# Third layer's attention in 8x8 squares: the rotary embedding's two sine products move from GpSimd to VectorE

**Profile.** One profiled execution on the slowest core, in us unless ns is written; L12 is line 12 of the kernel. 1 busy time (PEld: TensorE's weight loads), 2 busy tenths in 40 slices (PEclk: granted clock), 3 DMA queues, 4 the chain that ended last, 5 costly groups with the idle time before them and its releaser, 6 DMA issues. The chain is left out here.

```text
span 2676.1 us, 52309 instructions
## 1 busy us (share of the span) xinstructions
PE 2359.3 (88%) x19150; PEld 1099.8 (41%) x19151; DVE 2036.6 (76%) x2264; ACT 1444.8 (54%) x1917; POOL 339.6 (13%) x339
## 2 busy tenths in 40 slices
PE   4899879997799999999999999899728878875999
PEld 1344334444243343434434343345425557652333
DVE  7999677889799999999999999869412369537323
ACT  6332331310799998989898989323101168624101
POOL 4000000000000000000000000035140067418000
PEclk9999989998899999999999999989758969885999
DMA  5010102101500000000000000241414443152001
GB/s 204 0 22 27 48 4 52 50 1 26 121 10 14 15 10 11 10 11 10 11 10 11 10 10 10 87 169 33 160 55 163 172 145 102 65 157 58 0 1 63
DMA packets 86061, 143.00 MB, mean 53 GB/s; under 512 B 32322, under 2 KB 65986, under 8 KB 81730
## 3 DMA queue, kind: packets, MB, share of 16 engines
q1 hardware_dynamic: 77122, 110.39, 12.9%
q0 software_dynamic: 8704, 29.37, 3.5%
HBM read 87.30 MB, written 52.43 MB: 52 GB/s over the span
## 5 line engine op out<-in xcount | busy, mean ns | idle before, releaser
L1188 ACT ACTIVATE prob<-S 128x1024 f32<-128x1024 f32 x1024 | 951.2, 1065 | 84.4 <-PE S L1223 81.1
L1330 DVE TENSOR_TENSOR acc<-acc,prob 128x1024 f32<-128x1024 f32 x800 | 914.5, 1238 | 10.4 <-ACT prob L1188 10.4
L1223 PE MATMUL S<-Qst,Kst 128*32 128x512 f16 x8216 | 559.1, 382 | 39.4 <-DMA Qst<-q_parts 16.0
L1249 PE MATMUL PO<-prob,V 128*32 128x512 f32 x4096 | 551.9, 595 | 5.1 <-DVE X L1296 2.5
L1223 PEld LDWEIGHTS S<-Qst,Kst 128*32 128x32 f16 x8216 | 236.1, 97 | 468.2 <-issue 248.3
L435 PE MATMUL PT<-xflat,wreg 128*128 128x512 f16 x1440 | 317.9, 382 | 0.0
L843 DVE SCALAR_TENSOR_TENSOR X<-qpad,wd,X 128x1024 f32<-128x1024 f32 (+2 forms) x192 | 245.9, 1285 | 18.1 <-ACT X L540 11.9
L388 PE MATMUL PT<-xflat,wreg 128*128 128x512 f16 (+1 forms) x960 | 220.8, 390 | 23.5 <-ACT qpad L517 8.8
L435 PEld LDWEIGHTS PT<-xflat,wreg 128*128 128x128 f16 x1440 | 140.8, 98 | 181.7 <-issue 10.7
L1249 PEld LDWEIGHTS PO<-prob,V 128*32 128x32 f32 x4096 | 138.2, 110 | 108.8 <-issue 11.5
L2456 PE MATMUL bank<-B,w2s 128*64 128x512 f32 x720 | 154.7, 592 | 0.9 <-ACT A L2406 0.9
(11 more groups left out here) (272 smaller groups left out, 2595.0 us busy)
## 6 DMA issues: line engine op xcount, KB each, us to landing
qkv_by_expert<-qkvy SPq DMA_DIRECT2D x40, 384.0 KB, 2.6
Qst<-q_parts SPq DMA_DIRECT2D x68, 128.0 KB, 2.9
Kst<-k_parts SPq DMA_DIRECT2D x8, 1024.0 KB, 14.3
wreg<-L_conv_W_dram SPq DMA_DIRECT2D x2, 3200.0 KB, 26.6
qkvw<-qkv_w_dram SPq DMA_DIRECT2D x2, 3072.0 KB, 14.0
tokens_by_expert<-zeros SPq DMA_DIRECT2D x5, 1024.0 KB
attended_by_expert<-zeros SPq DMA_DIRECT2D x5, 1024.0 KB
qkvxs<-tokens_by_expert SPq DMA_DIRECT2D x40, 128.0 KB, 2.3
```

The lines of the kernel that those rows point to most:

```text
L1188: nc.scalar.activation(prob[:, k % PRING, :, :], S[:, k % RING, :, :], ACT.Exp, scale=SPLIT2).then_inc(exp_done, 1)
L1223: last = nc.tensor.matmul(S[r:r + HD, k % RING, hh, :], Kst[:, g * HG + h, m * P + r:m * P + r + HD], Qst[:, g, h, :], start=True, stop=True)
L1249: last = nc.tensor.matmul(PO[h * HD:(h + 1) * HD, :], V[:, m, (g * HG + h) * HD:(g * HG + h + 1) * HD], prob[:, u % PRING, h % 2, :], star ...
L1330: nc.vector.tensor_tensor(dst, a, prob[:, (g * UN + u) % PRING, :, :], ALU.add).then_inc(dve_add, 1)
```

**Starting point.**

- device time, median of 3 runs: 2670.4 us (2664.58 to 2672.42)
- the profiled execution: its time / its span: 2677.86 us / 2676.1 us
- TensorE / VectorE / ScalarE / GpSimd busy, share of the span: 88% / 76% / 54% / 13%
- mean granted TensorE clock, share of full speed: 0.934
- VectorE's first and last cosine product begin at: 2148.6 us / 2306.5 us

**Reference program.**

```python
def rotate(v, ang, bshape):
    p = v.reshape(*v.shape[:-1], -1, 2)
    c = jnp.cos(ang).reshape(bshape)
    s = jnp.sin(ang).reshape(bshape)
    o0 = p[..., 0] * c - p[..., 1] * s
    o1 = p[..., 0] * s + p[..., 1] * c
    return jnp.stack([o0, o1], axis=-1).reshape(v.shape)
...
q = _rope2(q.reshape(-1, WS, WS, HD)).reshape(B_, HEADS, N, HD)
k = _rope2(k.reshape(-1, WS, WS, HD)).reshape(B_, HEADS, N, HD)
attn = jax.nn.softmax(q * SCALE @ k.swapaxes(-2, -1), axis=-1)
out = (attn @ v).swapaxes(1, 2).reshape(B_, N, C)
```

**Patch.** VectorE computes the two half products of t2 itself, right behind the cosine product of the same pair. GpSimd keeps the gathers and the scatters, and no longer waits for the table of cosines and sines. Buffers, semaphore counts and everything else stay.

```diff
--- before.py
+++ after.py
@@ -2030,7 +2030,6 @@
             nc.gpsimd.memset(pb[:, :, :, :].rearrange("p b h n -> p (b h n)"), 0.0).then_inc(zeroed, 1)
             nc.gpsimd.memset(kT[:, :, :, :, :].rearrange("p b g h n -> p (b g h n)"), 0.0).then_inc(zeroed, 1)
             nc.gpsimd.memset(vx[:, :, :, HD:VW].rearrange("p b h o -> p (b h o)"), 1.0).then_inc(zeroed, 1)
-            pool.wait_ge(tab_in, 16)
 
             LATE = 1
 
@@ -2049,23 +2048,9 @@
                 nc.gpsimd.indirect_dma_start(out=Os, out_offset=bass.IndirectOffsetOnAxis(ap=pos[:, i:i + 1], axis=0),
                                              in_=ob[:, i % RING, :, :].rearrange("p h d -> p (h d)"), in_offset=None).then_inc(out_done[i % RING], 16)
 
-            def rotate(i):
-
-                pool.wait_ge(g_in[i % RING], 16 * (i // RING + 1))
-                if i >= 2:
-                    pool.wait_ge(r_ready, i - 1)
-                x = qkv[:, i % RING, 0:2 * C].rearrange("p (n two) -> p n two", two=2)
-                s = tab[:, 1, :].rearrange("p (n two) -> p n two", two=2)
-                o = t2[:, i % 2, :].rearrange("p (n two) -> p n two", two=2)
-                nc.gpsimd.tensor_tensor(o[:, :, 0], x[:, :, 1], s[:, :, 0], ALU.mult).then_inc(t2_done, 1)
-                nc.gpsimd.tensor_tensor(o[:, :, 1], x[:, :, 0], s[:, :, 1], ALU.mult).then_inc(t2_done, 1)
-
             for i in range(RING - 1):
                 gather(i)
-            rotate(0)
             for i in range(PAIRS + LAG + LATE):
-                if i + 1 < PAIRS:
-                    rotate(i + 1)
                 if RING - 1 <= i + RING - 1 < PAIRS:
                     gather(i + RING - 1)
                 if 0 <= i - LAG - LATE < PAIRS:
@@ -2078,6 +2063,13 @@
             def rope1(i, b, r):
                 dve.wait_ge(g_in[b], r * 16 + 16)
                 nc.vector.tensor_tensor(t1[:, b % 2, :], qkv[:, b, 0:2 * C], tab[:, 0, :], ALU.mult).then_inc(t1_done, 1)
+                x = qkv[:, b, 0:2 * C].rearrange("p (n two) -> p n two", two=2)
+                s = tab[:, 1, :].rearrange("p (n two) -> p n two", two=2)
+                o = t2[:, b % 2, :].rearrange("p (n two) -> p n two", two=2)
+                if again(i, 2):
+                    dve.wait_ge(r_ready, i - 1)
+                nc.vector.tensor_tensor(o[:, :, 0], x[:, :, 1], s[:, :, 0], ALU.mult).then_inc(t2_done, 1)
+                nc.vector.tensor_tensor(o[:, :, 1], x[:, :, 0], s[:, :, 1], ALU.mult).then_inc(t2_done, 1)
 
             def rope2(i, b, r):
                 dve.wait_ge(t1_done, i + 1)
```

**Estimate beforehand.** VectorE was taken to bound the steady part at about 5.2 us a pair; with TensorE and ScalarE then at 4.65, 0.55 us over some 25 pairs saves 14 us. Forecast 2656 us, range 2645 to 2668.

**After the run.** New time over old: 0.9944, so faster.

| | before | after |
|---|---|---|
| device time, median of 10 runs each | 2667.6 us (2659.05 to 2678.62) | 2653.2 us (2637.66 to 2659.05) |
| ratio | | 0.9944, 95% interval 0.9922 to 0.9967 |
| the profiled execution: its time / its span | 2677.86 / 2676.1 us | 2657.35 / 2655.6 us |
| VectorE's first cosine product begins at | 2148.6 us | 2153.8 us |
| the last scatter begins at | 2329.9 us | 2310.1 us |

The kernel is faster by 0.56%, 14.4 us between the medians. In the two profiled executions the stage is shorter by 25.0 us, more than the medians differ, and this is the first thing to explain. The stages behind take the same (346.2 and 345.5 us from the last scatter to the end of the span). The stage itself began 5.2 us later in the profiled execution after; no line ahead of it has changed.

A forecast was written before the change was run, and what follows sets the result against it.

The forecast's parts named there:

- The main cause: VectorE's cosine product and sum, GpSimd's sine products: the two engines slow each other; separated, 1.45 us a pair is saved.
- The reason given for the meeting: Cosine product (1.64 us average) and GpSimd's two sine products (0.85 us): the same gather releases them, so they run together.
- The terms of the sum: VectorE's pair: 1.45 us saved, 0.84 us back for two half products, ending at about 4.3 us, 0.6 less.
- The new limit: Steady pairs: TensorE and ScalarE, with 4.5 us or so of work, set the pitch, about 4.65 us with gaps.
- The step that failed: Steady part: VectorE is the limit at about 5.2 us a pair; 0.55 us saved over some 25 pairs, 14 us.
- The first pairs: From 2190 to 2210 us TensorE, at a granted clock of 0.66, sets the pace; these pairs gain little.

**Why the prediction was right, and where it was not.**

**The main cause.** VectorE's cosine product and rotary sum read two operands from SBUF, and were held while GpSimd's sine products ran: by about 2.0 us per pair in the steady part of the profiled execution of the kernel before, where the last 23 intervals between rotary sums average 5.31 us. The change takes GpSimd's products away. VectorE gets 0.84 us more work of its own, but its durations then add up to 4.22 us per pair without any holding, and the pairs come every 4.47 us, the pace of ScalarE. That it was the meeting and not the place of the work is shown twice. With the sine products left on GpSimd and only released one rotary sum later, the kernel took 2651.2 us, ratio 0.9924 (0.9898 to 0.995), which is the whole gain. And with unneeded products added on GpSimd that were made to run beside VectorE's, the changed kernel took 2677.2 us, ratio 1.0032 (1.0012 to 1.0052), at a granted clock of 0.91 to 1.00 in every stretch of 20 us from 2180 to 2300 us. As many products, shorter ones that mostly fell beside the maximum and the shift, gave 2655.7, and memsets of 1.9 us per pair gave 2647.0.

**The reason given for the meeting.** The prediction said that the products run together because the same gather releases them. In the steady part it is not the gather: GpSimd's products began right behind its scatter (at 2241.53 us, the scatter ended at 2241.51), with the gathers up to five pairs ahead, and in a second profile of the unchanged kernel, with the same gathers, they ran beside the maximum and the shift. Their place in the slot, not a common release, decides whether they meet VectorE's. The prediction also took GpSimd to have no more products from 2290 us on, where TensorE and ScalarE had become the limit; the products of three more pairs began between 2292.4 and 2300.9 us, but from 2293.9 us on VectorE's cosine products and sums were no longer held (0.68 to 0.70 us).

**The terms of the sum.** The prediction took 0.95 + 0.50 us off VectorE's pair for the holding, and as means over all 32 pairs 0.953 + 0.494 were measured. It added 0.42 us for each half product, from a product of the same size elsewhere; 0.422 were measured. But it took the mean of all pairs off the busy time of the steady ones, where the holding was about 2.0 us. So its 4.3 us of VectorE's busy time per pair were too many: after the change about 3.75 are measured. This did not reach the total, as another engine sets the pace.

**The new limit.** The prediction said that TensorE and ScalarE take over, at 4.65 us per pair with gaps. They do, at 4.47: the gaps that were added were too many, for ScalarE's instructions follow each other almost without any. That VectorE is no longer the limit was shown by leaving the two sine products out altogether: 2652.8 us, the time of the changed kernel (2653.2).

**The step that failed: one profile was taken for the kernel.** The prediction said that VectorE is the limit in the steady part of the stage, and counted 25 pairs at 0.55 us. That holds for the profiled execution alone. A second profile of the unchanged kernel had ScalarE at 19.4 to 19.5 of 20 us from 2200 us on, its copy of the transposed probabilities coming every 4.46 us, and a stage of 160.1 us against 181.3; there GpSimd's two products ran beside the maximum and the shift, or reached only partly into the cosine product (1.1 to 1.7 us instead of 2.8). The kernel before can run in either rhythm, and what the change is worth depends on how much of an execution is spent in the slow one.

**The first pairs.** The prediction gave them little gain, as TensorE was at a granted clock of 0.66 from 2190 to 2210 us and set the pace. In the profiled executions they gained too: from the first to the ninth rotary sum 34.7 us passed before and 29.8 after, and VectorE was held there for 1.15 us per pair on average. The stretch from 2190 to 2210 us was not a fixed cost either: the granted clock is 1.00 from 2180 to 2300 us in the profile after, and from 2200 to 2300 us in the second profile of the kernel before. About 4 us of the 25.0 by which the profiled stage shrank lie in the two intervals between rotary sums (6.63 and 6.35 us) that ran almost wholly at 0.50.

**Why the total came out close all the same.** The profiled pair of executions shows more than the sum had: 0.85 us a pair over 23 intervals between rotary sums, 19.5 us with the 4 us at the low clock, and the rest of the 25.0 us in the first pairs. The typical execution of the kernel before has less to lose. As an estimate, if the kernel after always needs about 157 us for the stage, a gain of 14.4 us in the medians means about 171 us in the typical stage of before, midway between the 160.1 and 181.3 us of its two profiles. As far as two profiles show it, a gain per pair that was too small and a slow rhythm that was counted for every execution offset each other. That 2656 us were predicted and 2653.2 measured is in part luck.

**What stays open.** What puts an execution of the kernel before into one rhythm or the other was not tried. Its two profiles are alike up to the ninth pair, with the same pattern of stretched products and a low granted clock, and part there. The first three lines are from the first profile, the others from the second:

```profile
2185.51 2.79 DVE L2087 TENSOR_TENSOR rqk<-t 128x512 f32<-128x512 f32 x1
2186.10 0.85 POOL L2060 TENSOR_TENSOR t<-qkv,tab 128x256 f32<-128x256 f32 x1
2186.90 0.84 POOL L2061 TENSOR_TENSOR t<-qkv,tab 128x256 f32<-128x256 f32 x1
...
2189.13 1.28 DVE L2087 TENSOR_TENSOR rqk<-t 128x512 f32<-128x512 f32 x1
2189.72 1.39 POOL L2060 TENSOR_TENSOR t<-qkv,tab 128x256 f32<-128x256 f32 x1
2191.08 0.83 POOL L2061 TENSOR_TENSOR t<-qkv,tab 128x256 f32<-128x256 f32 x1
```

In both the ninth rotary sum began 0.59 us ahead of GpSimd's first product. In the first profile it was held through both products; in the second it was held for 0.6 us, and GpSimd's first product grew to 1.39 us. The granted clock was 1.00 at that moment in both, and fell to 0.50 in the first profile only at 2190 us, so this fall of the clock did not begin its slow rhythm. How often each rhythm occurs can't be read from the times, as the start of the stage alone differs between 2134.6 and 2153.8 us in the profiles of this study, though the work ahead of it is the same in all.

**What to carry to other kernels.**

Before work is moved off GpSimd, look at what VectorE does in the microseconds in which it runs: in these runs work that lay beside VectorE's reads from PSUM cost it nothing, and work that lay beside its two-operand reads from SBUF could cost more than the whole instruction (2.09 us on one of 0.68). One semaphore count, which moved GpSimd's products to another place in the slot, brought here as much as moving them to VectorE. Where two engines meet like this, one profile shows one rhythm; take a second one of the same kernel before counting what is to be gained.

**What the runs showed of the hardware.**

Two things were not expected. First, who is held is not fixed: where the cosine product began 0.56 us ahead of GpSimd's by the records, VectorE was the one held, for 2.09 us, across both of GpSimd's products, and GpSimd's kept their 0.86 us; where unneeded products on GpSimd were released by the shift of the scores, the two engines took turns, and VectorE's half products and GpSimd's grew alike (0.42 to 1.07 us, 0.85 to 1.1 us). Wherever a held cosine product or rotary sum outlasted GpSimd's products, it ended 0.55 to 0.56 us after them, however early it had begun, in both profiles of the kernel before and with the products released later. Alone it takes 0.68 to 0.69 us, so by this estimate at most about 0.13 us of its work was done ahead of GpSimd's.

The Trainium skill, "SBUF — State Buffer", section "Who interferes with whom", says of the ports that the two engines share: "Issue order, not op shape, decides who blocks." The turns of the second case agree, where each instruction that grew had the other engine's ahead of it. In the first case the records show the instruction with the earlier start as the one that was held, and here the measurement decides, with the reservation that the starts of GpSimd's instructions are rough in a profile.

Second, memsets of 0.97 us on GpSimd, right beside VectorE's products, left these at 0.68 and 0.42 us to the hundredth: GpSimd's being at work does not by itself hold VectorE. The Trainium skill, on the same page and in the same section, says so of GpSimd instructions that only write, and this run agrees.
